# Row maxima computed 22 tiles ahead instead of 24 in a fused attention and feed-forward kernel

## The edit

The lead drops from 24 to 22 tiles. A unit's last tile then comes at step 9 of the unit before, and `max_split` moves from step 7 to step 9. `max_rows` stays at step 11. The attention half's layer norm statistics in the late schedule (`wo_stats`, `stats1`) move from steps 6 and 7 to 8 and 9, behind `max_split` in GpSimd's order. The number of tiles stays 512. By `tiles_before`, the first batch's steps 5 and 7 make one tile where they made two, and the last batch makes its last maxima at step 105 of 128, not at 103.

```diff
-LEAD = 24
+LEAD = 22
@@ tail_jobs
     if late:
-        at = {"wo": (1, 4), "stats": (1, 6), "x1T": (2, 0), "ffn1": ((2, 4), (2, 8), (2, 10), (2, 12)),
+        at = {"wo": (1, 4), "stats": (1, 8), "x1T": (2, 0), "ffn1": ((2, 4), (2, 8), (2, 10), (2, 12)),
@@ batch_steps
-            if s == 7 and chained:
+            if s == 9 and chained:
                 jobs.append(("max_split", u + 1))
             if s == MAX_ROWS_AT and chained:
                 jobs.append(("max_rows", u + 1))
```

## The program it belongs to

```python
q, k, v = (split(x @ W.T + b) for each of q, k, v)         # 4 x 16 heads x 1024 x 8
q_stp = q @ Wqs.T + bqs                                    # 3 components
cross_kv = cross(k @ Wks.T + bks, v @ Wvs.T + bvs)
scores = (q @ k.T + q_stp @ cross_kv.T) * temp
out = softmax(scores) @ v
x = layernorm(x + out @ Wo.T + bo)
x = layernorm(x + relu(x @ W1 + b1) @ W2 + b2)
```

## Baseline

| what | before |
|---|---|
| median of three runs | 779.09 us |
| profiled execution, its own time and its span | 776.69 us, 774.9 us |
| TensorE busy | 733.5 us, 95% |
| VectorE busy | 661.6 us, 85% |
| ScalarE busy | 621.9 us, 80% |
| GpSimd busy | 219.5 us, 28% |
| VectorE maximum of a 128 x 1024 tile | 512 of them, mean 1216 ns |
| chain of work that ended last | PE 75%, DVE 11%, issue 5%, ACT 4%, DMA 4% |
| TensorE's wait for a bank that VectorE still reads (L518) | 7.7 us in all, 20 times |

### Profiler output for the unedited kernel

How to read it: one execution, slowest core, us unless ns; L and a number is a source line. 1 busy time by engine, 2 the same in 40 slices (tenths; PEclk the granted TensorE clock), 3 DMA queues, 4 the chain that set the end, 5 groups by cost and what they waited for, 6 DMA issues and landing times.

```text
span 774.9 us, 19725 instructions
## 1 busy us (share of the span) xinstructions
PE 733.5 (95%) x7245; PEld 207.7 (27%) x7245; DVE 661.6 (85%) x733; ACT 621.9 (80%) x1199; POOL 219.5 (28%) x344
## 2 busy tenths in 40 slices
PE   8499999999999999999999999999999999999996
PEld 4012222222232223222232222323232222222324
DVE  6678989899899998899899898989899998999314
ACT  4016988898888898899988898898988888889872
POOL 3300130614122350364123260364013310332212
PEclk9669999999999999999999999999999999999999
DMA  3626000034445000134436000134336000110010
GB/s 129 140 44 153 7 9 7 23 79 89 88 81 141 8 6 8 37 77 91 89 76 141 12 7 8 34 76 95 75 67 132 19 9 7 36 31 5 4 28 14
DMA packets 40832, 42.30 MB, mean 55 GB/s; under 512 B 17488, under 2 KB 27600, under 8 KB 40736
## 3 DMA queue, kind: packets, MB, share of 16 engines
q1 hardware_dynamic: 40736, 41.05, 24.3%
HBM read 21.00 MB, written 18.19 MB: 51 GB/s over the span
## 4 chain that ended last, share of the span: by engine, by line
PE 75%; DVE 11%; issue 5%; ACT 4%; DMA 4%; SPq 1%; POOL 0%; POOLq 0%; DVEq 0%; ACTq 0%
PE pv_bank L536 29%; PE score_bank L499 27%; PE score_bank L545 13%; DVE neg_max L967 8%; ACT probs L816 3%; PE row_bank L518 3%; DMA stacked_max<-max_row 1%; PE pv_bank L632 1%; DMA recips_kept<-head_sums 1%; DMA q_op<-stacked_max 1%; DVE stats L848 0%; PE pv_bank L721 0%; PE score_bank L656 0%; PE score_bank L587 0%; DVE rest L892 0%
## 5 line engine op out<-in xcount | busy, mean ns | idle before, releaser
L967 DVE TENSOR_REDUCE neg_max<-row_bank 128x1 f32<-128x1024 f32 x512 | 601.6, 1216 | 66.8 <-PE row_bank L518 62.3
L816 ACT ACTIVATE probs<-score_bank 128x512 f32<-128x512 f32 x1024 | 550.4, 597 | 81.0 <-issue 59.4
L518 PE MATMUL row_bank<-k_op,q_op 51*128 51x512 bf16 x1024 | 317.4, 391 | 16.8 <-DMA k_op<-stacked_kb 8.3
L499 PE MATMUL score_bank<-q_op,k_op 54*128 54x512 bf16 x1024 | 311.2, 382 | 13.3 <-ACT probs L816 8.7
L536 PE MATMUL pv_bank<-probs,v_cur 128*32 128x256 f32 (+1 forms) x2840 | 292.9, 484 | 1.4
L499 PEld LDWEIGHTS score_bank<-q_op,k_op 54*128 54x128 bf16 x1024 | 67.5, 93 | 296.6 <-ACT probs L816 261.0
L536 PEld LDWEIGHTS pv_bank<-probs,v_cur 128*32 128x32 f32 x2840 | 56.3, 107 | 137.9 <-issue 92.1
L518 PEld LDWEIGHTS row_bank<-k_op,q_op 51*128 51x128 bf16 x1024 | 64.0, 94 | 44.3 <-DVE neg_max L967 32.5
L1045 POOL CAST max_parts<-neg_max 128x16 bf16<-128x16 f32 x32 | 6.3, 196 | 210.4 <-DVE neg_max L967 210.4
L1086 POOL TENSOR_TENSOR pre_ln<-y_raw,x_b 128x128 f32<-128x128 f32 x28 | 12.8, 458 | 150.9 <-ACT y_raw L799 150.7
L773 ACT ACTIVATE max_row<-pv_bank 128x128 bf16<-128x128 f32 x32 | 9.0, 283 | 31.8 <-PE pv_bank L601 31.4
(11 more groups left out here) (128 smaller groups left out, 379.7 us busy)
## 6 DMA issues: line engine op xcount, KB each, us to landing
k_op<-stacked_k SPq DMA_DIRECT2D x32, 192.0 KB
q_op<-stacked_q SPq DMA_DIRECT2D x30, 192.0 KB
stacked_q<-q_parts SPq DMA_DIRECT2D x15, 192.0 KB, 2.3
stacked_k<-k_parts SPq DMA_DIRECT2D x15, 192.0 KB, 3.0
xT<-x_t SPq DMA_DIRECT2D x4, 512.0 KB, 5.0
resid_in<-x SPq DMA_DIRECT2D x8, 256.0 KB, 3.1
stacked_q<-q_parts SPq DMA_DIRECT2D x15, 128.0 KB, 2.7
stacked_k<-k_parts SPq DMA_DIRECT2D x15, 128.0 KB, 3.1
```

Source lines behind the costliest of these rows:

```text
L499: nc.tensor.matmul(bank[:], k_op[rows, 2 * g + pair, c * P:(c + 1) * P], q_op[rows, 2 * g + pair, qh * HALF:(qh + 1) * HALF], start=True, ...
L518: mm = nc.tensor.matmul(half_of(bank, kh), q_op[r:r + KB, 2 * g + pair, q0:q0 + P], half_of(k_op[r:r + KB, 2 * g + pair], kh), start=True, ...
L816: nc.scalar.activation(probs[:, c % PROBS_RING, hh, :], bank[:], ACT.Exp).then_inc(S["score_read"], 1)
L967: nc.vector.tensor_reduce(neg_max[:, unit % 2, hh, t:t + 1], bank[:], AX_X, ALU.max, negate=True).then_inc(S["row_read"], 1)
```

## Forecast, written ahead of the run

TensorE was taken as the bound, 95% busy, with VectorE close behind. Catch-up -1.5, end +0.15 and waits +0.5 summed to about -0.9 us, from 779.09 to 778.2 us, range 775.2 to 781.6.

## Measured

Change in run time: -0.75%.

The kernel after took 772.98 us, the kernel before 777.65 us beside it, 4.7 us by the medians of five runs each. One run of the kernel after was in the slow state (1281.35 us) and is left out of all that follows; without it the median is 772.92 us, and the ratio is 0.9925, 95% interval 0.990 to 0.995, which would be 5.8 us. Run again later on one other chip it took 772.18 us against 775.66 us: 0.9955, interval 0.994 to 0.9971, 3.5 us. The profiled execution after took 772.98 us with a span of 771.2 us.

A forecast was written before the change was run, and what follows sets the result against it.

The forecast's parts named there:

- Two catch-up steps lose their second tile: First batch: two steps each drop 0.60 us of matmul behind 0.45 us of waiting for VectorE; minus 1.5 us in all.
- The division's slack shrinks towards nothing: Before the turning of the rows on TensorE, 31 times: some 1.4 us left, less elsewhere; 0.5 us of waits allowed.
- The later statistics keep room before their transpose: Layer norm statistics moved later still leave seven steps before their transpose, GpSimd only 28% busy; no time charged.
- The end pays 0.15 us: End of the kernel: two steps with maxima take 3.08 us, two without 2.93; plus 0.15 us.
- The strongest way to the other side: VectorE lags a whole maximum; TensorE stands about 0.2 us at the turning, 31 times: 784.5 us; slower by over 0.5%: 0.12.

## Looking back

### Why the prediction was wrong

The change moved the lead of the row maxima from 24 tiles to 22, with the division of the maxima two steps later. The forecast was no difference, 0.9 us faster; measured were 4.7 us (0.990 to 0.995) in the first comparison and 3.5 us (0.994 to 0.9971) in the second.

The main cause is the catch-up of the first batch, the steps that make a second tile of maxima until the lead is reached. With lead 24 steps 5 and 7 do; with lead 22 they don't, and steps 5 to 7 take 5.2 us for 7.6. That was so in each of nine traces, by whether the two tiles were there, but for one 5.65 us, where only the two tiles were left out (its reason stands below). With only the two tiles left out of the kernel before, it took 773.79 us against 775.66, 2.2 us less by the ratio (0.9956 to 0.9985). With the old catch-up put into the kernel after, steps 5 to 7 went back to 7.63 us and the gain fell to 1.8 us (0.9962 to 0.9993). So the catch-up is the larger part and not all; what the rest may be is said below, with the rows' DMA. The tiles themselves are not saved: they are made in the last batch, where two steps with them take 3.08 us and without them 2.93.

Point by point:

- *Two catch-up steps lose their second tile: minus 1.5 us.* The right place and sign, and the mis-sized term, the step that failed: 2.40 us. The forecast priced 0.60 us of matmul and 0.45 us of waiting, twice 1.05, and then cut it for an overlap that no row showed. The two steps lost 1.05 and 0.90 us. It also left out the step between them, 0.45 us, which has one tile in both kernels. There the order of the heads was out of step with the order of the scores, so matmuls that run side by side on the two halves of the partitions stood on the same half. With one tile in step 6, but on the wrong half, that step took 1.51 us, also where step 5 had no second tile; with one on the right half, 1.07 us.
- *The division's slack shrinks towards nothing, 0.5 us of waits in all.* Right in kind: the shortest slack fell from 2.3 to 0.05 us, and TensorE waited 0.9 us in five waits. In the unit from which it was read, 0.89 us were left and not 1.4 (its own rows add up to 1.5): VectorE ended the last maximum 2.3 us after its matmul began, where the sum had 1.7. But no loss of that size shows at the end. With every interval between ScalarE's copies of the rows, one a unit, taken at its shortest in four traces of each lead, it is 674.7 us from the third copy to the end with lead 24 and 674.2 us with lead 22.
- *The later statistics keep room before their transpose.* Right: with only the division and the statistics moved, at the old lead, the ratio was 0.9995 (0.9977 to 1.0012).
- *The end pays 0.15 us.* Right: 2.93 us before and 3.08 us after for the two steps, in every trace.
- *The strongest way to the other side, 784.5 us*, didn't come: five short waits, not 31.
- What the sum left out altogether is the wait for the rows' DMA at the second unit of the later batches, which differs from execution to execution by up to 2 us each. The DMA stands in the queue behind two that spread the inverted softmax sums. With it issued ahead of them, the three intervals from first to second unit of these batches came to 64.92 us (old lead) and 63.54 us (new lead); these 1.4 us are no gain by themselves, since other intervals are longer with lead 22. Over these, the four traces with lead 24 and the old DMA order had 1.4 to 3.7 us more in all, the three with lead 22 only 0.3 to 1.9 us. And with the new DMA order the old lead took 775.12 us and the new one 773.03 us, 2.1 us apart, near the 2.4 us of the catch-up. So the 1.3 us by which 3.5 exceeds the 2.2 of the two tiles is most likely this wait, but that is argued and not shown. The gain of 1.8 us with the old catch-up kept is clear of noise. Whether it is that lead 22 makes the wait shorter isn't settled: the 95% intervals of the kernels compared overlap, and the traces are few.
- The range, 775.2 to 781.6 us, was set around one median of three runs. The kernel before itself gave 773.0 to 781.0 us over its runs here, and the median of three stood 1.4 us high beside the 777.65 of five. That explains a part of the miss on the low side; lowered by 1.4 us the range would begin at 773.8 us, still above the 772.98 measured.

### What to carry to other kernels

When matmuls of two streams share the array by halves, a step that adds one more of one stream costs more than its own time: it also unpairs every step up to the next one that shifts the order back, so price the whole stretch between the two. A running-ahead distance has a price at the start, where it must be caught up (here 2.4 us), and may have next to none at the end (here 0.15 us); so try a shorter lead while the slack of what hangs on it is above zero. Leads other than 24 and 22 were not run. And look at what stands ahead of the transfer that the bottleneck needs: here it landed just behind a pair of DMAs of which one waits for the other. Putting it first gave 2.0 us (0.9952 to 0.9983), though it moved up to 1 us of waiting to another unit.

### What the runs showed of the hardware

- Two matmuls of 54 and 51 rows on different halves of the partitions started within 0.01 us of each other, 0.39 us each; on the same half they started 0.22 us apart. That made 1.07 us or 1.51 us of a step with one tile of maxima in either case, and 1.53 or 1.97 us of another.
- Ten matmuls of 128x512 took 2.69 to 3.75 us in nine traces while the granted clock rose from 1.2 to 2.4 GHz. In one trace it rose between 51 and 52 us, in another between 54 and 55. The same kernel gave 2.69 and 3.43 us; why isn't known.
- The store of the rows of maxima, the same DMA once a unit, let its loads go 1.47 us after its issue where nothing stood ahead of it, and 4.67 us after it behind the spreading of the sums.
- Away from the opening and the waits for DMAs, most intervals between the same two points of the program repeated to 0.01 us from chip to chip (21.74 us for the third unit in all nine traces).
